# A four-layer convolution block on eight cores: load, first norm and spline in one stage, mixing with 64 stationary columns, spreads on GpSimd

## The chip, the cores and the metric

One Trainium2 chip, all eight of its cores. Each core takes two of the sixteen images and runs the same program; nothing is exchanged between cores. The metric is device time in microseconds of the slowest core, and the time of a kernel is the median of its runs.

## The reference

The input is 16 images of 256 x 256 pixels and 32 channels, in float32. Four layers follow one another, each of the form x + layer(groupnorm(x)), with 16 groups of two channels:

```
x = x + spline(gn(x))    # layer 0: cubic B-splines, 8 bases per channel, weights W
x = x + relu(modes1(gn(x)) + gn(x) @ W1.T + b1)
                         # layer 1: DCT over width, real FFT over height, keep 32 x 32 modes,
                         # mix channels with a complex 32 x 32 matrix for each mode, transform back
x = x + scan(gn(x))      # layer 2: rows in order, each row added to the one before, a 5-tap convolution, relu
x = x + gelu(modes3(gn(x)) + gn(x) @ W3 + b3)
                         # layer 3: 2-D FFT, 16 x 16 modes, complex mixing, transform back
```

## The kernel before

The two images of a core stay on the chip in `X`, 128 partitions (4 column phases times 32 channels) by 2 x 16384 values. `ARENA` is the work space that every stage divides anew. A stage is a `nc.Block()`: one instruction list for each engine, ordered by semaphores written by hand, and at its end all engines wait for one another. The stages are, in order, `load_images`, `first_norm`, `spline_layer`, `forward(1)`, `mix(1)`, `inverse(1)`, `norm(2)`, `scan`, `forward(3)`, `mix(3)`, `inverse(3)`.

`load_images` brings the first image in 32 tiles: SyncE (SP) issues a transfer for each (`land`), TensorE (PE) turns it, ScalarE (ACT) copies it from PSUM to its place (L346), VectorE (DVE) takes its statistics (L362) between the small steps that build the spline's constants. Then SP and GpSimd (POOL) each issue eight copies for the first pair of chunks (`spline_fetch`, L557): a pair is 1024 columns of `X`, copied four times so that each of four lanes holds a different spline term. `first_norm` is a chain of small VectorE steps with two matmuls and a square root (L445 to L466); SP and POOL issue the second pair meanwhile. `spline_layer` goes over 64 chunks: VectorE clamps (L614, three times a chunk), ScalarE squares (L685), TensorE sums with weights (L710), VectorE adds the sums to `X`. The second image is landed and turned in this stage.

`forward` reduces an image to its low modes: at its end TensorE turns 32 blocks into eight banks of PSUM (L878), ScalarE copies five of the banks and VectorE three (L929, L813), and TensorE folds over the height (L895). `mix` multiplies each mode by its own matrix: four chunks in layer 1 and two in layer 3. For a chunk, VectorE lays out the moving columns (L995), TensorE runs for each of its modes four matmuls of 32 stationary and 8 moving columns side by side in four column groups (L1036), and ScalarE or VectorE takes the sums out (`take`, L955, L956). The weights come in pieces of 1 MB, two to a chunk in layer 1 and one in layer 3 (`fetch_weights`). `inverse` first deals the mixed modes out (L1098, L1268), makes waves from them (L1230), copies the waves into `MIXER`, whose other half VectorE fills with 32 copies of the channel weights (`spread_weights`, L1140, two instructions), and then runs 64 chunks of four matmuls (L1255). GpSimd fills the moving tiles (L1193) and stages chunks (L1155).

In float32 every matmul but the transposes stands in the trace as two records, each with its own weight load (PEld).

Of the kernel before, what the change touches and what calls it, by code (L numbers as in the profile page):

```python
# [12 lines left out]
P = 128  # L13
# [3 lines left out]
def build_program(nc, x, grid, spline_w, r_pack, w1t, b1, w2, b2, k_pack, w3, b3,  # L17
# [4 lines left out]
    ACT = mybir.ActivationFunctionType  # L22
# [17 lines left out]
    with ctx:  # L40
# [240 lines left out]

        def x_tile(n):
            return X[:, n * CH:(n + 1) * CH]
# [18 lines left out]
        def load_images():  # L302

            turned, copied = S("turned"), S("tile_in_place")
            BANKS = 8

            with nc.Block() as block:
                @block.gpsimd
                def _(eng):
                    for t in (wc, vms):  # L310
                        eng.memset(t[:, :], 0.0).then_inc(c_cleared, 1)
                    for dst, src in const_loads:
                        eng.dma_start(dst, src).then_inc(c_loaded, 16)

                    eng.wait_ge(c_cleared, 2)
                    for dst, src in block_loads:
                        eng.dma_start(dst, src).then_inc(c_loaded, 16)
                    spline_places(eng)
                    eng.wait_ge(S("places_made"), 1)
                    eng.wait_ge(c_loaded, 16 * (len(const_loads) + len(block_loads)))  # L320
                    eng.wait_ge(copied, TILES - 1)
                    spline_fetch(eng, range(1), 1)

                @block.sync
                def _(eng):
                    for dst, src in knot_loads:
                        eng.dma_start(dst, src).then_inc(S("knots_loaded"), 16)
                    eng.dma_start(ident[:, :], c_ident).then_inc(S("ident_loaded"), 16)
                    for n in range(TILES):
                        land(eng, n)  # L330
                    eng.wait_ge(copied, TILES - 1)
                    spline_fetch(eng, range(1), 0)

                @block.tensor
                def _(eng):
                    eng.wait_ge(S("ident_loaded"), 16)
                    for n in range(TILES):
                        if n >= BANKS:
                            eng.wait_ge(copied, n - BANKS + 1)
                        turn_tile(eng, n, n % BANKS).then_inc(turned, 1)  # L340

                @block.scalar
                def _(eng):
                    for n in range(TILES):
                        eng.wait_ge(turned, n + 1)
                        eng.activation(x_tile(n), PS[:, n % BANKS, :], ACT.Copy).then_inc(copied, 1)  # L346

                @block.vector
                def _(eng):
                    tiles, links = iter(range(TILES)), iter(range(1000))  # L350

                    def every_second():

                        if next(links) % 2:
                            measure()

                    def measure():

                        n = next(tiles, None)
                        if n is not None:  # L360
                            eng.wait_ge(copied, n + 1)
                            eng.bn_stats(stats[:, n * 6:n * 6 + 6], x_tile(n))  # L362

                    for _ in range(FIRST_MEASURED):
                        measure()
                    spline_constants(eng, every_second)
                    for _ in range(TILES):
                        measure()
# [21 lines left out]
        def fetch_weights(eng, layer, n):  # L390

            pack = r_pack if layer == 1 else k_pack
            if n >= len(PIECE):
                eng.wait_ge(*pieces_mixed(layer, n - len(PIECE) + 1))
            i, part = divmod(n, PARTS_K[layer])
            src = pack[i].rearrange("p (a k i) -> p a k i", a=4, i=C)[:, :, part * KP:(part + 1) * KP, :]
            eng.dma_start(PIECE[n % len(PIECE)].rearrange("p (a k i) -> p a k i", a=4, i=C), src)\
               .then_inc(piece_loaded(layer, n)[0], 16)
# [82 lines left out]
        def first_norm():  # L481

            sums = [PS[:, 4 + n, 0:1] for n in range(2)]
            with nc.Block() as block:
                @block.sync
                def _(eng):
                    spline_fetch(eng, range(1, 2), 0)
                    for n in range(TILES, TILES + AHEAD // 2):
                        land(eng, n)

                @block.gpsimd
                def _(eng):
                    spline_fetch(eng, range(1, 2), 1)

                @block.vector
                def _(eng):
                    first_norm_vector(eng, 0, sums)

                @block.tensor
                def _(eng):  # L500
                    for n in range(2):
                        first_norm_tensor(eng, 0, sums, n)
# [1173 lines left out]
```

## Time and profile before

| | us |
|---|---|
| three runs | 1164.66, 1165.06, 1168.83 |
| median | 1165.06 |
| the profiled execution, its own time | 1162.31 |
| its span on the slowest core, core 7 | 1160.5 |
| load and first norm, to the first clamp | 0 to 63.4 |
| spline | 63.4 to 449.1 |
| forward, mixing, inverse of layer 1 | 449.1 to 517.5, to 553.5, to 662.3 |
| norm and scan | 662.3 to 981 |
| forward, mixing, inverse of layer 3 | 981 to 999.3, to 1011.1, to 1160.5 |

The profiled execution is 1.8 us longer than its span, which is what lies before the first and behind the last instruction. It stands 2.75 us below the median of the runs. Stage ends are read from the timeline, where an engine's wait before its first instruction of a stage is put down to the program's branch between blocks (PEq or POOLq with the line of a `nc.Block()`).

### The profile page before, as it was taken

To read this page: it belongs to the slowest core of one execution; us is meant where nothing else is said; L and a number is where in the kernel's file an instruction comes from. 1 tells how busy PE (TensorE), PEld (TensorE's weight loads), DVE (VectorE), ACT (ScalarE), POOL (GpSimd) and SP (SyncE) were. 2 spreads that over 40 slices of the span, in tenths; PEclk is the share of its full clock that TensorE was granted. 3 is DMA by queue.
4 is the path that set the end of the run, shared out by engine and by line. 5 is a ranking of instruction groups with operands and counts; after the bars stand their busy time and mean duration, and the time that the engine had idled before them with its cause. 6 is when DMAs were issued, how large, how long until landed. Compare 5 with 4: busy or idle time off the path is not lost. (4 is left out here: it accounts for less than half of the span.)

```text
span 1160.5 us, 24241 instructions; the slowest of 8 cores (1155.6 to 1160.5 us)
## 1 busy us (share of the span) xinstructions
PE 1025.6 (88%) x9858; PEld 519.3 (45%) x9858; DVE 891.8 (77%) x1567; ACT 820.3 (71%) x927; POOL 569.0 (49%) x676
## 2 busy tenths in 40 slices
PE   5369999999999999954688899999999998579998
PEld 4223233322222224744455555555555554456665
DVE  5669999998999998963879835555555556797787
ACT  3379999999999996631899544455544552388898
POOL 6224555655576640000878424444444444298674
PEclk9779999999999999985798999999999998689999
DMA  7778888777787862024000020000000000013334
GB/s 235 190 186 222 210 220 222 187 176 196 167 203 176 196 148 73 1 92 132 7 1 1 1 86 1 1 1 1 2 1 2 1 1 1 3 56 117 120 120 173
DMA packets 51870, 113.94 MB, mean 98 GB/s; under 512 B 13952, under 2 KB 14464, under 8 KB 51504
## 3 DMA queue, kind: packets, MB, share of 16 engines
q1 hardware_dynamic: 38640, 78.24, 24.0%
q0 software_dynamic: 13120, 34.16, 12.5%
q8 instruction: 78, 1.28, 0.4%
q14 instruction: 32, 0.26, 0.1%
HBM read 28.47 MB, written 16.78 MB: 39 GB/s over the span
## 5 line engine op out<-in xcount | busy, mean ns | idle before, releaser
L685 ACT ACTIVATE arena<-arena,spline_knots 128x2048 f32<-128x2048 f32 x192 | 367.1, 1998 | 14.9 <-DVE arena L614 14.9
L710 PE MATMUL ps<-arena,w_taps 128*32 128x512 f32 x3072 | 357.9, 600 | 18.2 <-ACT arena L685 16.0
L557 POOL DMA_DIRECT2D arena<-images x256 | 213.0, 840 | 192.5 <-DVE arena L614 165.6
L614 DVE TENSOR_SCALAR arena<-arena,spline_knots 128x2048 f32<-128x2048 f32 x192 | 256.5, 1342 | 25.7 <-PE ps L710 11.3
L1524 POOL TENSOR_TENSOR images<-images,arena 64x256 f32<-64x256 f32 (+1 forms) x192 | 133.5, 695 | 190.2 <-ACT arena L1497 180.1
L710 PEld LDWEIGHTS ps<-arena,w_taps 128*32 128x32 f32 x3072 | 88.8, 109 | 266.2 <-issue 174.6
L1465 DVE SCALAR_TENSOR_TENSOR arena<-ps,small,arena 128x128 f32<-128x128 f32 (+1 forms) x256 | 90.1, 352 | 128.2 <-PE ps L1585 127.6
L1585 PE MATMUL ps<-arena,w_taps 128*128 128x130 f32 (+1 forms) x1024 | 182.4, 301 | 2.5 <-DVE arena L1465 0.4
L1585 PEld LDWEIGHTS ps<-arena,w_taps 128*128 128x128 f32 x1024 | 133.4, 190 | 99.6 <-DVE arena L1465 99.6
L1155 POOL COPY arena<-images 64x512 f32<-64x512 f32 x128 | 156.6, 1256 | 38.2 <-PE ps L1255 37.2
L1497 ACT ACTIVATE arena<-ps,small 128x520 f32<-128x520 f32 x64 | 44.6, 697 | 152.9 <-DVE arena L1465 149.4
L1255 PE MATMUL ps<-arena 128*64 128x256 f32 x1024 | 138.6, 411 | 6.8 <-ACT arena L1268 5.4
L1572 PE MATMUL ps<-pad_cols,pad_rows 64*128 64x390 bf16 x456 | 112.7, 326 | 0.0
L1483 ACT ACTIVATE arena<-images,row_shift,row_scale 128x256 f32<-128x256 f32 x189 | 106.3, 595 | 5.0 <-PEq L522 4.1
L1268 ACT ACTIVATE arena<-images 64x512 f32<-64x512 f32 x96 | 99.1, 1084 | 1.3 <-PE ps L1255 1.0
L1268 ACT ACTIVATE arena<-ps 64x512 f32<-64x512 f32 (+1 forms) x108 | 89.3, 838 | 8.1 <-PE ps L1230 4.7
L1255 PEld LDWEIGHTS ps<-arena 128*64 128x64 f32 x1024 | 72.3, 145 | 46.5 <-issue 9.9
L1310 DVE TENSOR_TENSOR images<-images,arena 128x512 f32<-128x512 f32 x64 | 75.7, 1204 | 20.1 <-ACT arena L1291 20.1
L1313 DVE SCALAR_TENSOR_TENSOR images<-ps,small,images 128x512 f32<-128x512 f32 x64 | 50.8, 794 | 15.5 <-PE ps L1255 15.4
L1230 PE MATMUL ps<-w_inverse,spectrum_stage 32*64 32x64 f32 x1024 | 33.9, 300 | 29.3 <-ACT arena L1268 9.4
L298 PE MATMUL ps<-ident,images 128*128 128x128 f32 x256 | 45.2, 319 | 14.3 <-DMA images<-in_x 14.0
L1448 DVE STREAM_TRANSPOSE arena<-images 128x256 f32<-128x256 f32 x128 | 55.5, 434 | 0.3 <-POOL images L1524 0.3
(196 smaller groups left out, 1096.8 us busy)
## 6 DMA issues: line engine op xcount, KB each, us to landing
arena<-images SPq DMA_DIRECT2D x256, 128.0 KB, 4.5
arena<-images POOLq DMA_DIRECT2D x256, 128.0 KB, 4.6
images<-in_x SPq DMA_DIRECT2D x64, 256.0 KB, 6.2
out<-arena SPq DMA_DIRECT2D x64, 256.0 KB, 2.0
arena<-in_r_pack SPq DMA_DIRECT2D x8, 1024.0 KB, 6.8
arena<-in_k_pack SPq DMA_DIRECT2D x2, 1024.0 KB, 8.6
w_taps<-in_w SPq DMA_DIRECT2D x40, 4.0 KB, 1.7
w_forward<-in_c_dw POOLq DMA_DIRECT2D x1, 128.0 KB, 3.2
```

What stands on the lines that cost most here:

```text
L557: eng.dma_start(PAIR[k % 2][lane * C:(lane + 1) * C, q * 2 * SC:(q + 1) * 2 * SC], X[q * C:(q + 1) * C, k * 2 * SC:(k + 1) * 2 * SC])\
L614: eng.tensor_scalar(SQ[n % 4].rearrange("p (q n) -> p q n", q=Q), u, ktab[:, at + d:at + d + 1], ktab[:, at + 3 + d:at + 4 + d], ALU.max, ...
L685: eng.activation(SQ[n % 4], SQ[n % 4], ACT.Square, bias=ktab[:, at + 6 + d:at + 7 + d]).then_inc(squared, 1)
L710: last = eng.matmul(PS[q * C:(q + 1) * C, i % 3 * 2 + part, :], diag[:, at:at + C], SQ[n % 4][:, q * SC:(q + 1) * SC], start=(d == 0), sto ...
L1155: copy(MOVING[n % len(MOVING)][k][OF_X[k]], columns(n)[OF_X[k]].rearrange("p h j -> p j h")).then_inc(staged_at(k, n)[0], 1)
L1255: last = eng.matmul(bank(n)[OF_X[k], :, jj], MIXER[k][:, n % CPI * 2 + jj, :], MOVING[n % len(MOVING)][k][:, jj, :], start=True, stop=True)
L1268: return eng.activation(dst, src, ACT.Copy)
L1465: eng.scalar_tensor_tensor(v, product((h - 1) % H), bias_neg2[:, :], z, ALU.max, ALU.add)\
L1483: ins = eng.activation(dst, src, ACT.Identity, bias=row_shift[half, e:e + 1], scale=row_scale[half, e:e + 1])
L1524: return eng.tensor_tensor(x, x, r[half, parity, :, :, shift:shift + J], ALU.add)
L1572: eng.matmul(PS[:, 5, 0:6 * JS].rearrange("p (r b j) -> p r b j", r=3, b=B), pad_rows[:, :], pad_cols[:, :].rearrange("p (b j) -> p b j", ...
L1585: last = eng.matmul(product(h), w, v, start=(shift == 1 and d == 0), stop=(d == 1))
```

## The change

The first three stages become one block, so that no engine waits there for the others' lists to end; inside it, each engine waits on semaphores alone. SP and GpSimd issue the first pair once 26 tiles are in place instead of 31, and go on with the second pair at once. Mixing uses two matmuls of 64 stationary and 16 moving columns where it used four of 32 and 8: two quarters share a matmul, and of its output `take` reads the half that belongs together. The weights are packed to match on the host, in one run of 8 KB per partition. A filler (`keep_busy`) is a 128 x 128 by 512 matmul into an unused bank; fillers stand around the first norm's matmuls, at the end of `forward`, ahead of, between and behind the pieces of the mixing, and around the first waves. The two spreads at the start of `inverse` move from VectorE to GpSimd, inside `mix`. Of the eight turned banks ScalarE now copies six in layer 1 and all eight in layer 3; the last bank goes to PSUM bank 0 instead of 3, and TensorE waits for ScalarE's first copy there and no longer for the end of the norm's chain; in layer 3 the norm's matmuls stand at blocks 16, 24 and 31 instead of 12, 20 and 24, and ScalarE no longer waits for the norm's statistics.

```diff
+        def keep_busy(eng, bank, times, cols=CH):
+            for _ in range(times):
+                eng.matmul(PS[:, bank, 0:cols], ident[:, :], X[:, 0:cols], start=True, stop=True)
@@ SyncE and GpSimd, end of the load @@
-                    eng.wait_ge(copied, TILES - 1)
+            eng.wait_ge(copied, 26)
@@ the one block: tensor @@
+                    load_tensor(eng)
+                    eng.wait_ge(c_loaded, ALL_CONSTS)
+                    eng.wait_ge(copied, TILES)
+                    keep_busy(eng, 7, 1)
+                    first_norm_tensor(eng, 0, first_sums, 0)
+                    keep_busy(eng, 7, 1)
+                    first_norm_tensor(eng, 0, first_sums, 1)
+                    keep_busy(eng, 7, 6)
@@ forward @@
-            turned_bank = (0, 1, 2, 4, 5, 6, 7, 3)
+            turned_bank = (0, 1, 2, 4, 5, 6, 7, 0)
+            BY_ACT = {1: 6, 3: 8}[layer]
-                        if layer == 3 and c in (12, 20, 24):
+                        if layer == 3 and c in (16, 24, 31):
-                            eng.wait_ge(S(f"norm_chain_{layer}"), NORM_LINKS[layer])
+                            eng.wait_ge(vt_a, acts_before + 1)
+                    keep_busy(eng, 5, 2 if layer == 1 else 1)
-                        eng.wait_ge(S("norm_chain_3"), 2)
-                    for b in range(5):
-                        if b == (0 if layer == 1 else 3):
+                    for b in range(BY_ACT):
+                        if b == (0 if layer == 1 else 6):
@@ mix @@
+        def spread_first(eng, k):
+            half, columns = (slice(0, P // 2), slice(P // 2, P))[k], slice(k * P // 2, (k + 1) * P // 2)
+            at = k * J * (P // 2)
+            dst = ARENA[half, at:at + J // 2 * (P // 2)].rearrange("p (j m) -> p j m", m=P // 2)
+            return eng.tensor_copy(dst, wcs[half, columns].unsqueeze(1).broadcast_to([P // 2, J // 2, P // 2]))
+                @block.gpsimd
+                def _(eng):
+                    for k in range(2):
+                        if layer == 1:
+                            eng.wait_ge(*pieces_mixed(layer, (4, 6)[k]))
+                        elif k:
+                            eng.wait_ge(*pieces_mixed(layer, 1))
+                        spread_first(eng, k).then_inc(S(f"weights_spread_of_{layer}"), 1)
+                    keep_busy(eng, 5, 2 if layer == 1 else 1)
-                                for a in range(4):
-                                    last = eng.matmul(PS[a * C:(a + 1) * C, u, k * 8:(k + 1) * 8], w[:, a * KP + kk, :],
-                                                      stage[u][:, :, k * 4 + a], start=True, stop=True)
+                                for b in range(2):
+                                    last = eng.matmul(PS[b * 64:(b + 1) * 64, u, k * 16:(k + 1) * 16],
+                                                      w[:, (2 * kk + b) * 64:(2 * kk + b + 1) * 64],
+                                                      stage[u][:, :, k * 4 + 2 * b:k * 4 + 2 * b + 2],
+                                                      start=True, stop=True)
+                            if n + 1 < nchunk * parts:
+                                keep_busy(eng, 5, 1, 512)
+                    keep_busy(eng, 5, 2)
@@ inverse @@
+                    keep_busy(eng, 7, 1)
                     eng.wait_ge(dealt, 4)
                     make_waves(range(WAVES), range(CG))
+                    keep_busy(eng, 7, 3)
-                    for k in range(2):
-                        spread_weights(eng, k, 0)
```

SyncE, from the last tiles of the first image to the third pair; `arena<-images` is a copy of a pair, `images<-in_x` a tile. Before:

```order
L291 DMA images<-in_x 128x512 [waits turned] x16
L557 DMA arena<-images 32x1024 [waits tile_in_place]
L557 DMA arena<-images 32x1024 x7
L307 UNCONDITIONAL_BRANCH
L485 UNCONDITIONAL_BRANCH [waits barrier_Pool_Activation_PE_DVE_SP_release]
L557 DMA arena<-images 32x1024 x8
L291 DMA images<-in_x 128x512 [waits turned] x4
L484 UNCONDITIONAL_BRANCH
L586 UNCONDITIONAL_BRANCH [waits barrier_Pool_Activation_PE_DVE_SP_release]
L291 DMA images<-in_x 128x512 [waits turned] x4
L557 DMA arena<-images 32x1024 [waits clamped]
```

and now:

```order
L296 DMA images<-in_x 128x512 [waits turned] x16
L534 DMA arena<-images 32x1024 [waits tile_in_place]
L534 DMA arena<-images 32x1024 x15
L296 DMA images<-in_x 128x512 [waits turned] x8
L534 DMA arena<-images 32x1024 [waits clamped]
```

The two barriers between the first pair, the second pair and the tiles of the second image are gone; the order of the transfers is the same.

TensorE in the first mixing stage, one row for each run of matmuls of one shape (stationary columns x moving columns). Before:

```order
L1036 MATMUL ps<-spectrum_stage,arena 32x8 [waits weights_0,spectrum_ready]
L1036 MATMUL ps<-spectrum_stage,arena 32x8 x63
L1036 MATMUL ps<-spectrum_stage,arena 32x8 [waits weights_1]
L1036 MATMUL ps<-spectrum_stage,arena 32x8 x63
L1036 MATMUL ps<-arena 32x8 [waits weights_2,spectrum_ready]
```

and now, with the fillers in L285:

```order
L285 MATMUL ps<-images,ident 128x512 x2
L1055 MATMUL ps<-spectrum_stage,arena 64x16 [waits weights_0,spectrum_ready]
L1055 MATMUL ps<-spectrum_stage,arena 64x16 x31
L285 MATMUL ps<-images,ident 128x512
L1055 MATMUL ps<-spectrum_stage,arena 64x16 [waits weights_1]
L1055 MATMUL ps<-spectrum_stage,arena 64x16 x31
L285 MATMUL ps<-images,ident 128x512
L1055 MATMUL ps<-arena 64x16 [waits weights_2,spectrum_ready]
```

A piece of weights is now 32 matmuls instead of 64, and a filler follows each piece but the last, which two follow.

GpSimd, from the end of the first forward stage into the inverse. Before:

```order
L789 MEMSET arena 128x1024 [waits v_turned]
L770 UNCONDITIONAL_BRANCH
L1178 UNCONDITIONAL_BRANCH [waits barrier_Pool_Activation_PE_DVE_SP_gather]
L1181 MEMSET w_taps 128x512
L1193 COPY arena<-h_inverse 64x512 [waits taps_cleared]
```

and now:

```order
L791 MEMSET arena 128x1024 [waits v_turned]
L772 UNCONDITIONAL_BRANCH
L989 UNCONDITIONAL_BRANCH [waits barrier_Pool_Activation_PE_DVE_SP_gather]
L941 COPY arena<-wc_scaled 64x2048 [waits pieces_mixed] x2
L982 UNCONDITIONAL_BRANCH
L1202 UNCONDITIONAL_BRANCH [waits barrier_Pool_Activation_PE_DVE_SP_gather]
L1205 MEMSET w_taps 128x512
L1217 COPY arena<-h_inverse 64x512 [waits taps_cleared]
```

The two spreads of 64 x 2048 stand in the mixing stage now, behind the fourth and the sixth piece of weights.

## Rows read from the trace of the kernel before

**Rows 1.** The page of the whole run: head, and busy time of each engine.
```profile
span 1160.5 us, 24241 instructions; the slowest of 8 cores (1155.6 to 1160.5 us)
...
PE 1025.6 (88%) x9858; PEld 519.3 (45%) x9858; DVE 891.8 (77%) x1567; ACT 820.3 (71%) x927; POOL 569.0 (49%) x676
```

**Rows 2.** Timeline, 35 to 64: start, length, engine, line, operation, count, wait before.
```profile
35.48 0.60 ACT L346 ACTIVATE images<-ps 128x512 f32<-128x512 f32 x1 [0.40 <-PE ps L298]
...
39.36 5.44 DVE L362 BATCH_NORM_STATS2 stats<-images 128x6 f32<-128x512 f32 x9
...
40.00 20.86 SPq L557 DMA_DIRECT2D arena<-images  x16
...
51.70 1.02 DVE L445 BATCH_NORM_AGGREGATE small<-stats 128x2 f32<-128x192 f32 x1 [6.91 <-PEq L307]
...
63.40 5.12 DVE L614 TENSOR_SCALAR arena<-arena,spline_knots 128x2048 f32<-128x2048 f32 x4 [5.69 <-PEq L484]
```

**Rows 3.** The page: ScalarE's costliest group; spread copies, size and landing.
```profile
L685 ACT ACTIVATE arena<-arena,spline_knots 128x2048 f32<-128x2048 f32 x192 | 367.1, 1998 | 14.9 <-DVE arena L614 14.9
...
arena<-images SPq DMA_DIRECT2D x256, 128.0 KB, 4.5
```

**Rows 4.** Timeline of TensorE in the first mixing stage.
```profile
520.27 2.52 PE L1036 MATMUL ps<-spectrum_stage,arena 128*32 128x8 f32 x171 [5.76 <-DVE spectrum_stage L995]
...
526.33 1.30 PE L1036 MATMUL ps<-spectrum_stage,arena 128*32 128x8 f32 x83 [3.55 <-issue]
...
530.44 1.89 PE L1036 MATMUL ps<-arena 128*32 128x8 f32 x128 [2.22 <-issue]
...
549.57 1.36 PE L1036 MATMUL ps<-arena 128*32 128x8 f32 x86 [1.56 <-issue]
```

**Rows 5.** The page, DMA queues: the queue that carries TensorE's instructions.
```profile
q8 instruction: 78, 1.28, 0.4%
```

**Rows 6.** Busy time in a stretch of the first mixing; then clock, DMA share, GB/s.
```profile
517.80:528.00 10.20, 4.18 (x296) 4.09 (x299) 4.34 (x22) 0.27 (x2) 0.00 (x0) 0.50 0.93 298
```

**Rows 7.** Timeline: steady spline matmuls; wave matmuls inside the third layer's inverse.
```profile
77.64 5.36 PE L710 MATMUL ps<-arena,w_taps 128*32 128x512 f32 x48
...
1025.04 1.20 PE L1230 MATMUL ps<-w_inverse,spectrum_stage 32*64 32x64 f32 x32
```

**Rows 8.** The chain that ended last: start, length, what.
```profile
1039.66 1.01 PE ps L1255 x8
```

**Rows 9.** Groups of TensorE by shape: the fillers behind the first inverse.
```profile
L1263 PE MATMUL ps<-images,ident 128*128 128x512 f32 x14 | 6.3, 600 | 0.0
```

**Rows 10.** Timeline, 503 to 568: end of the first forward stage, start of the inverse.
```profile
503.88 1.89 DVE L813 COPY arena<-ps 128x512 f32<-128x512 f32 x3 [1.01 <-PE ps L878]
...
555.85 3.07 DVE L1140 COPY arena<-wc_scaled 64x2048 f32<-64x2048 f32 x2
...
558.24 3.67 ACT L1268 ACTIVATE arena<-ps 64x512 f32<-64x512 f32 x4 [2.34 <-PE ps L1230]
...
563.91 3.65 PE L1255 MATMUL ps<-arena 128*64 128x256 f32 x16
```

**Rows 11.** GpSimd's groups, 1011 to 1013.3 and 1013.4 to 1016.4.
```profile
L1193 POOL COPY arena<-h_inverse 64x512 f32<-64x512 f32 x3 | 2.5, 840 | 18.2 <-POOLq L973 18.1
...
L1193 POOL COPY arena<-h_inverse 64x512 f32<-64x512 f32 x3 | 3.9, 1288 | 0.3
```

**Rows 12.** Timeline, 981 to 1022: third layer, forward, mixing and inverse.
```profile
981.17 3.81 DVE L410 BATCH_NORM_AGGREGATE small<-spectrum_stage 128x2 f32<-128x384 f32 x2 [1.79 <-PEq L1419]
...
981.17 2.80 PE L878 MATMUL ps<-ident,arena 128*128 128x128 f32 x12 [0.97 <-PEq L1419]
...
991.94 3.61 PE L895 MATMUL ps<-h_forward,arena 128*32 128x32 f32 x232 [0.88 <-DVE arena L813]
...
1003.71 2.66 ACT L955 ACTIVATE arena<-ps 32x64 f32<-32x64 f32 x24 [4.78 <-PE ps L1036]
...
1021.62 3.49 PE L1255 MATMUL ps<-arena 128*64 128x256 f32 x16 [0.17 <-DVE arena L1155]
```

More of the change, by code:

```diff
@@ L300, in turn_tile @@
             return last
[L302 to L320, printed above, removed]
-                    eng.wait_ge(copied, TILES - 1)
[L322 to L368, printed above, removed]
@@ new lines, in load_scalar, with load_vector, every_second, measure @@
+        def load_scalar(eng):
+            for n in range(TILES):
+                eng.wait_ge(turned, n + 1)
+                eng.activation(x_tile(n), PS[:, n % BANKS, :], ACT.Copy).then_inc(copied, 1)
+        def load_vector(eng):
+            tiles, links = iter(range(TILES)), iter(range(1000))
+            def every_second():
+                if next(links) % 2:
+                    measure()
+            def measure():
+                n = next(tiles, None)
+                if n is not None:
+                    eng.wait_ge(copied, n + 1)
+                    last = eng.bn_stats(stats[:, n * 6:n * 6 + 6], x_tile(n))
+                    if n == TILES - 1:
+                        last.then_inc(S("first_measured"), 1)
+            for _ in range(FIRST_MEASURED):
+                measure()
+            spline_constants(eng, every_second)
+            for _ in range(TILES):
+                measure()
@@ L479, in first_norm_scalar @@
             eng.activation(gstd[:, e:e + 1], geps[:, e:e + 1], ACT.Sqrt).then_inc(S(f"first_norm_act_{e}"), 1)
[L481 to L502, printed above, removed]
-                @block.scalar
-                def _(eng):
-                    first_norm_scalar(eng, 0)
         def norm_tensor(eng, layer, sums, n):
@@ L569, in spline_layer @@
             sums = [PS[:, 6 + n, 0:1] for n in range(2)]
+            first_sums = [PS[:, 4 + n, 0:1] for n in range(2)]
             NORM_AT = NSC // 2 - 4
@@ L587, in _ @@
                 def _(eng):
+                    load_sync(eng)
+                    spline_fetch(eng, range(1, 2), 0)
+                    for n in range(TILES, TILES + AHEAD // 2):
+                        land(eng, n)
                     rest = iter(range(TILES + AHEAD, 2 * TILES))
@@ L810, in _ @@
                     norm_vector(eng, layer, sums)
-                    for b in range(5, 8):
+                    for b in range(BY_ACT, 8):
                         eng.wait_ge(vturn, before * 8 + b + 1)
@@ L882, in _ @@
                     per = KM // 4
-                    eng.wait_ge(vt_a, (before + 1) * 5)
-                    eng.wait_ge(vt_d, (before + 1) * 3)
+                    eng.wait_ge(vt_a, acts_before + BY_ACT)
+                    if BY_ACT < 8:
+                        eng.wait_ge(vt_d, dves_before + 8 - BY_ACT)
                     for e in range(2):
```

64 lines of the change are left out of this document (50 added, 14 removed).

## The prediction, on record before the run

> **What bounds the kernel now.** I read the page first, then the timeline at each place that the change touches, then busy time and clock in those stretches. No engine fills the span: TensorE, the busiest, has 88% [rows 1], and each stage has its own limit. The question is which wait ends last at the edges between stages, where the change works.
>
> At the start, VectorE's last statistics of the first image end at 39.36 + 5.44 = 44.80, but the norm's first step stands at 51.70, after 6.91 us of waiting for the end of the block; the norm's chain ends at 63.40 - 5.69 = 57.71, and the first clamp waits again for the end of a block [rows 2]. What holds both blocks open is SyncE: it issues the sixteen copies of the first two pairs from 40.00 on, 20.86 us, 1.30 us each [rows 2]. In the spline itself ScalarE has 192 squares of 1.998 us, 384 us, and waits only 14.9 us in all [rows 3]; its length does not depend on when it starts.
>
> In the first mixing TensorE runs 1024 records from 520.27 to 549.57 + 1.36 = 550.93, 30.66 us. The records come in bursts at 2.52 / 171 = 14.7 ns each, and between bursts stand waits of 1.6 to 3.6 us put down to nothing but "issue"; the later bursts are 128 records apart [rows 4]. The instruction queue has 78 transfers of 1.28 MB in all [rows 5]; TensorE's 9858 matmuls and 9858 weight loads [rows 1] over 78 are 253 instructions a transfer, and 128 records with their loads are 256. So I read the gaps as waits for instructions, one transfer for 128 records, and 30.66 / 8 = 3.8 us a transfer. TensorE's granted clock is 0.50 there, 1.2 GHz [rows 6].
>
> **Term 1, one block at the start.** Two barriers go. SyncE's wait is now for 26 tiles: the 26th copy ends at 35.48 + 0.60 = 36.08 [rows 2]. Eight copies at 1.30 us are issued by 46.5 and land 4.5 us later [rows 3], at 51.0. The norm can start at 44.8 and takes what it took, 57.71 - 51.70 = 6.0 us: 50.8. The fillers between its two matmuls can add 0 to 0.9 us. Earlier copies share the transfers with the last five tiles; those could come late by some us, but VectorE measures nine tiles in a row until 44.8, and that hides it. The first clamp then stands at about 51.4 instead of 63.40: **12.0** us saved (10.5 to 12.5). Queued behind on SyncE are the second pair (issued by 57, needed two chunks, 12 us, after the first) and the tiles of the second image; all move with it. Six fillers ahead of the first spline matmul cost 5 to 11 us of TensorE, hidden under the chain's end, the first clamp (5.12 / 4) and the first square (2.0); at the half clock some 2 us stick out, and the spline's four buffers take most of that.
>
> **Term 2, mixing in layer 1.** Half the matmuls, twice as wide: 128 records a chunk instead of 256. What such a record costs no row shows. From below: steady spline matmuls give 5.36 / 48 = 112 ns for 512 columns in four column groups, 0.87 ns per column and group [rows 7]; eight inverse matmuls of 64 stationary columns, two groups, take 1.01 us [rows 8] where streaming gives 4 x 256 x 0.87 = 0.89, so 15 ns more for each; 16 columns stream in 7, together 22 ns. From above: the waves, also 64 stationary columns, take 1.20 / 32 = 38 ns each [rows 7]. I take 30, between the two. A filler is two records, 6.3 / 7 = 0.90 us [rows 9], and 0.12 for coming back to two groups. A chunk is 128 x 30 ns + 2 x 1.02 = 5.9 us; four chunks less one filler 22.5 us. The instructions, 526 records, need 4.1 transfers, 15.7 us, and no longer bind. **8.2** saved; 4.0 at 38 ns, 16 if instructions bind again. Fillers before the first chunk may make it late (0 to 1.1): **-0.4**. The pieces of weights are fetched five ahead and at 298 GB/s [rows 6] a piece takes 3.5 us against 2.9 of TensorE, so they should not be late by more than a filler.
>
> **Term 3, smaller edges.** VectorE copies two banks instead of three at 1.89 / 3 us ahead of the first fold [rows 10], ScalarE one more in the same time: **0.3** (0 to 0.6). In the inverse of layer 1 VectorE's wave copies begin when its two spreads end, 555.85 + 3.07 = 558.92, ScalarE's at 558.24 [rows 10]: 0.7. The first sixteen large matmuls take 3.65 us at the half clock [rows 10] against 2 x 1.01 [rows 8]; at most 1.6, of which staging gives back most; 0.3. Together **1.0** (0.5 to 2.0). In layer 3 the same two are 0.8, and up to 1.5 of 3.49 [rows 12], where TensorE is later on the chain that ended last [rows 8]: **1.5** (0.8 to 2.5). In its forward stage ScalarE and the second half of the turns waited for the statistics, 981.17 + 3.81 = 984.98; now sixteen turns instead of twelve at 2.80 / 12 = 0.23 us lie beside them, and copies run along. My count puts the fold at 990.8 instead of 991.94: **1.1** (0.6 to 1.4). In the mixing of layer 3 ScalarE's 24 copies [rows 12] follow the first chunk, whose 64 records of 30 ns take what 128 of 14.7 took: 0.
>
> **Term 4, the spreads on GpSimd.** They were 3.07 us of VectorE [rows 10]. In layer 1 they stand behind the fourth and sixth piece, with chunks to spare. In layer 3 the first starts with the block, beside VectorE's laying out of chunk 0, which is on the path. Beside VectorE's copies a GpSimd fill took 1.288 us instead of 0.840 [rows 11], so the two slow each other. What VectorE loses lies between nothing and the whole spread, 64 x 2048 like VectorE's 1.5 us one, which GpSimd does no faster, say 2.4: I take **-0.8**. The Trainium skill ("SBUF — State Buffer", section "Who interferes with whom") says that VectorE's two-port copies and GpSimd share one port pair under an exclusive lock: whoever comes second stands still for the other's whole instruction. The slower fills agree with a conflict. By that rule the layer 3 term would be the whole spread, some 1.6 us worse than the sum below.
>
> **Sum.** 12.0 + 8.2 - 0.4 + 0.3 + 1.0 + 1.5 + 1.1 - 0.8 = 22.9. The profiled execution took 1162.3 us, so 1139.4; the median of the runs stands 2.75 us above it, so **1142** for the runs.
>
> **Rivals.** *Instructions bind again* (fast mixing): loads of 64 columns hide, a record costs near 15 ns, and the mixing saves 16: 1134. For it: 14.7 ns holds at 32 columns, whatever streams. Against it: both 64-column rows are slower.
>
> *The mixing gains nothing because the clock stays at its half level*: fillers at 1.8 us, records at 40 ns; a chunk is 9.0, four less one filler 33.9, a loss of 3.3 instead of 8.2, and the 1.0 of warmer inverses goes too: 1154. For it: the clock was at 0.50 throughout this stretch though TensorE counted as busy for 41% of it [rows 6]. Against it: full-width fillers are what the mixing had none of.
>
> *The gaps are not instructions.* The gaps sum to 30.66 - 1024 x 14.7 ns = 15.6 us. If they stay and the records cost 30 ns, the mixing takes 38.1: 1158. For it: no row names their cause. Against it: their spacing of 128 records and the size of the queue's transfers. The Trainium skill ("Runtime: NRT & Kernel Launch", section "Instruction fetch mechanics") has the next block fetched while the present one runs, and the crossing mostly hidden; by that rule this rival would be the likely one. The trace agrees with the page's block of 256 instructions, and its gaps say that the hiding fails for such short matmuls.
>
> *Slower*: one mechanism, that two column groups do not overlap their weight loads, so that the waves' 38 ns in four concurrent tiles becomes 76 in two. Then a chunk is 128 x 76 + 2040 ns = 11.8 us, the mixing 46.0, 15.4 lost instead of 8.2 saved, and the first chunk of layer 3 takes 4.9 us instead of 1.9: 1142 + 23.6 + 3.0 = 1169. It decides from 70 ns on, where 0.576 us lost per ns eats the 22.9. For it: the waves' pitch is the only row with a short moving side. Against it: the inverse's 127 ns a record leaves no room for 76 unhidden.
>
> **How the numbers follow.** 60% for the forecast (1136 to 1150), 13% fast mixing, 12% half clock, 8% gaps that stay, 5% slower records, 2% that the start gives less than half (1149). The range 1130 to 1154 runs from the best ends of all terms (12.5 + 15.6 + 0.6 + 2.0 + 2.5 + 1.4, 34.6) to a mixing that gains nothing; the cases above it hold under 2 in 10. A measurement of this kernel can tell about 0.5%, 5.8 us, from no change: faster takes in all cases up to 1158, though not the last one wholly, 0.91; same 0.05; slower 0.04.
>
> **What would show it.** First clamp near 51.4 and no wait of VectorE for a branch before it; the spline still near 386 us long. In the first mixing 512 matmul records instead of 1024, about 30 ns apart, clock 1.00, no issue gap over 1 us, and 22 to 23 us from first to last. VectorE's wave copies beside ScalarE's. The forecast is wrong if the clock stays at 0.50 in the mixing, if a chunk takes over 7 us, or if the first pair lands after 53.

## The result, and the profile after the change

The changed kernel takes 1145.03 us (median of 4 runs, 1143.20 to 1146.22), the kernel before 1165.15 beside it: a ratio of 0.9828, 95% interval 0.9813 to 0.9843. That is 20.1 us of the 22.9 forecast, 3 us above the predicted 1142 and inside the range. In some executions of these kernels the cores of one die show a lower clock and take some per cent longer (1222.64 us in one of the changed kernel); the times given here are medians of the others. The profiled execution took 1146.22 us, on core 1. Head, engines and the queue of TensorE's instructions answer to [rows 1, 5]:

```profile
span 1144.3 us, 23074 instructions; the slowest of 8 cores (1133.1 to 1144.3 us)
...
PE 1068.6 (93%) x9286; PEld 539.5 (47%) x9286; DVE 887.1 (78%) x1559; ACT 822.9 (72%) x931; POOL 576.5 (50%) x680
...
q8 instruction: 74, 1.21, 0.4%
```

TensorE is busier with fewer matmuls: half the mixing's records are gone, and fillers came in. The cores now differ by 11.2 us instead of 4.9. So I measure stages as the mean over the eight cores of the two profiled executions, between the same marks in both (the first clamp, the first mixing record, and so on). They add up to the mean span, which fell from 1159.1 to 1139.7, by 19.4 us:

| stretch | before, us | after, us | saved | forecast |
|---|---|---|---|---|
| start to first clamp | 62.2 | 51.6 | 10.7 | 12.0 |
| first to last clamp of the spline | 376.1 | 374.2 | 1.9 | 0 |
| last clamp to first mixing record | 80.8 | 79.9 | 1.0 | -0.1 |
| mixing of layer 1, first to last record | 31.6 | 23.3 | 8.3 | 8.2 |
| end of that to the last large matmul of its inverse | 103.4 | 103.5 | -0.1 | 1.0 |
| from there to the statistics of layer 3 | 326.8 | 326.1 | 0.7 | 0 |
| statistics to the fold's end, layer 3 | 15.8 | 13.8 | 2.0 | 1.1 |
| fold's end to first mixing record, layer 3 | 3.9 | 5.7 | -1.8 | -0.8 |
| mixing of layer 3 | 5.8 | 8.7 | -2.9 | 0 |
| end of that to the last large matmul of layer 3 | 145.4 | 144.9 | 0.5 | 1.5 |
| behind that, to the end of the span | 7.2 | 8.1 | -0.9 | 0 |

Three groups of rows show where the numbers come from. First the start on core 1, the latest of all, as in [rows 2] (start, length, engine, line, operation, count, wait before):

```profile
37.95 0.60 ACT L349 ACTIVATE images<-ps 128x512 f32<-128x512 f32 x1 [0.41 <-PE ps L303]
38.57 17.65 SPq L534 DMA_DIRECT2D arena<-images  x16
39.16 7.80 POOL L534 DMA_DIRECT2D arena<-images  x16 [17.91 <-ACT images L349]
40.67 5.44 DVE L365 BATCH_NORM_STATS2 stats<-images 128x6 f32<-128x512 f32 x9
46.15 1.02 DVE L449 BATCH_NORM_AGGREGATE small<-stats 128x2 f32<-128x192 f32 x1
52.43 0.36 DVE L470 TENSOR_TENSOR w_taps<-channel_eye,stats 128x192 f32<-128x192 f32 x1
54.98 5.12 DVE L604 TENSOR_SCALAR arena<-arena,spline_knots 128x2048 f32<-128x2048 f32 x4 [2.19 <-DMA arena<-images]
```

Both barriers are gone: the norm's first step follows the statistics at once, where it had waited 6.91 us. But here the 26th copy ends at 38.55, 2.5 us later than in [rows 2], the statistics at 46.11, and the first clamp waits 2.19 us more for the pair of tiles. On the other cores the first clamp stands between 49.8 and 54.5, and on all eight it is the pair that releases it, after a wait of 0.4 to 2.2 us.

Then the first mixing, TensorE alone, as in [rows 4], and busy time, clock and DMA in two stretches of it, as in [rows 6] (PE, weight loads, VectorE, ScalarE, GpSimd, then clock, DMA share, GB/s):

```profile
509.13 1.95 PEld L1055 LDWEIGHTS ps<-spectrum_stage,arena 128*64 128x64 f32 x64 [1.35 <-DVE spectrum_stage L1013]
509.13 2.04 PE L1055 MATMUL ps<-spectrum_stage,arena 128*64 128x16 f32 x64 [0.52 <-DVE spectrum_stage L1013]
511.11 1.13 PE L285 MATMUL ps<-images,ident 128*128 128x512 f32 x2
512.16 2.04 PE L1055 MATMUL ps<-spectrum_stage,arena 128*64 128x16 f32 x64
...
530.35 2.04 PE L1055 MATMUL ps<-arena 128*64 128x16 f32 x64
...
508.00:524.00 16.00, 15.48 (x332) 11.22 (x330) 8.13 (x37) 1.72 (x8) 1.90 (x1) 1.00 0.72 254
524.00:533.00 9.00, 9.00 (x199) 6.88 (x199) 4.79 (x16) 2.27 (x11) 1.91 (x1) 1.00 0.01 2
```

A piece and its filler stand 3.03 us apart, 64 records take 2.04, so 32 ns each; the clock is at its full level, 2.4 GHz, and no wait for "issue" is left. The weight loads fill 1.95 of the 2.04 us: the record is about as long as its load.

The instruction queue in the mixing, before (core 7, 520 to 551) and now (core 1, 508 to 533), in transfers, MB and share:

```profile
q8 instruction: 8, 0.13, 1.7%
```

```profile
q8 instruction: 4, 0.07, 1.0%
```

Before, one such transfer of 16 KB stands ahead of each of the seven waits of [rows 4]: every burst begins 1.3 to 1.6 us behind the end of one. So the waits for "issue" are waits for instructions.

Last, layer 3 between fold and inverse, and the same kind of stretches there:

```profile
976.69 1.13 PE L285 MATMUL ps<-images,ident 128*128 128x512 f32 x2
978.43 1.88 POOL L941 COPY arena<-wc_scaled 64x2048 f32<-64x2048 f32 x1 [5.45 <-SPq L982]
978.46 2.35 DVE L1004 TENSOR_TENSOR arena<-arena,small 32x1 f32<-32x1 f32 x4 [0.30 <-PEq L772]
978.46 1.10 PE L285 MATMUL ps<-images,ident 128*128 128x512 f32 x2 [0.64 <-PEq L772]
980.84 1.49 DVE L1013 TENSOR_SCALAR spectrum_stage<-arena,small 64x64 f32<-64x64 f32 x8
982.38 3.60 PE L1055 MATMUL ps<-spectrum_stage,arena 128*64 128x16 f32 x64 [2.83 <-DVE spectrum_stage L1013]
985.91 2.08 PE L285 MATMUL ps<-images,ident 128*128 128x512 f32 x2
987.92 3.60 PE L1055 MATMUL ps<-arena 128*64 128x16 f32 x64
...
978.00:980.00 2.00, 1.10 (x2) 0.30 (x2) 1.70 (x3) 0.02 (x1) 1.57 (x1) 1.00 0.01 4
980.00:982.00 2.00, 0.00 (x0) 0.00 (x0) 1.91 (x11) 0.00 (x0) 0.31 (x1) 1.00 0.00 0
982.00:986.00 4.00, 3.62 (x65) 3.58 (x65) 3.92 (x13) 0.00 (x0) 0.00 (x0) 0.50 0.02 4
```

GpSimd's spread starts 0.03 us ahead of VectorE's four tiny additions, which take 2.35 us here and 0.63 when the spread is moved (below). TensorE has nothing to do from 979.56 to 982.38, and when the first chunk comes the clock is at its half level, 1.2 GHz: 64 records take 3.60 us, 56 ns each. These are the 1.8 and the 2.9 us that the table loses.

### The profile page after: what moved, and what is told of

It reads as the page before. It is cut to its first block and busy times, and to the rows that moved or that the text cites. A ratio compares the mean times of both kernels' runs of the same rounds, so it can differ in the third digit from the quotient of the medians.

```text
span 1144.3 us, 23074 instructions; the slowest of 8 cores (1133.1 to 1144.3 us)
## 1 busy us (share of the span) xinstructions
PE 1068.6 (93%) x9286; PEld 539.5 (47%) x9286; DVE 887.1 (78%) x1559; ACT 822.9 (72%) x931; POOL 576.5 (50%) x680
## 5 line engine op out<-in xcount | busy, mean ns | idle before, releaser
L604 DVE TENSOR_SCALAR arena<-arena,spline_knots 128x2048 f32<-128x2048 f32 x192 | 256.1, 1338 | 19.4 <-PE ps L710 13.3
L1281 PE MATMUL ps<-arena 128*64 128x256 f32 x1024 | 140.9, 416 | 6.8 <-ACT arena L1294 6.2
L303 PE MATMUL ps<-ident,images 128*128 128x128 f32 x256 | 44.7, 323 | 16.4 <-DMA images<-in_x 15.6
L1239 PE MATMUL ps<-ident,images 128*128 128x128 f32 x256 | 54.3, 336 | 0.4 <-DVE images L1336 0.2
```

The costliest lines, as they stand in the source:

```text
L604: eng.tensor_scalar(SQ[n % 4].rearrange("p (q n) -> p q n", q=Q), u, ktab[:, at + d:at + d + 1], ktab[:, at + 3 + d:at + 4 + d], ALU.max, ...
L1281: last = eng.matmul(bank(n)[OF_X[k], :, jj], MIXER[k][:, n % CPI * 2 + jj, :], MOVING[n % len(MOVING)][k][:, jj, :], start=True, stop=True)
```

## The experiments

Theory: the start gives its gain by itself; the first mixing was bound by its instructions' transfers and needs half the records and the clock both; layer 3 loses to two separate things, VectorE standing still beside GpSimd, and the clock. Rivals: the fillers (the clock) alone made the mixing's gain, or the wider stationary alone; the 56 ns of layer 3 are not the clock.

**The start alone.** Everything else is put back: 32 stationary columns, no fillers in the mixing and the inverse, VectorE's spreads, the old banks of turns.

```diff
-            turned_bank = (0, 1, 2, 4, 5, 6, 7, 0)
-            BY_ACT = {1: 6, 3: 8}[layer]
+            turned_bank = (0, 1, 2, 4, 5, 6, 7, 3)
+            BY_ACT = 5
...
-                    keep_busy(eng, 7, 3)
...
+                    for k in range(2):
+                        spread_weights(eng, k, 0)
```

> The kernel before with the one block at the start alone (its fillers included), everything else as before. If the start's gain lasts, the first clamp comes 10 to 11 us earlier on the mean of the cores, the spline keeps its length, and the time is about 1153, some 12 us under before. Rival: the spline is paced by transfers and gives the gain back: the last clamp at the old time and 1160 to 1165.

Measured 1152.48 us, ratio 0.9892 (0.9873 to 0.9911) to 1164.14 of before: 11.7 us by the median. First clamps stand at 50.9 in the mean, the spline takes 374.6, the first mixing 31.9 as before. On core 6, its slowest:

```profile
35.38 17.92 SPq L535 DMA_DIRECT2D arena<-images  x16
...
52.47 5.12 DVE L605 TENSOR_SCALAR arena<-arena,spline_knots 128x2048 f32<-128x2048 f32 x4 [2.91 <-DMA arena<-images]
```

From the first issue to the first clamp, released by the pair, are 17.1 us.

**32 stationary columns, with the fillers.** The rest is the changed kernel; only the mixing's matmuls, and the packing of its weights, are as before.

```diff
-                                for b in range(2):
-                                    last = eng.matmul(PS[b * 64:(b + 1) * 64, u, k * 16:(k + 1) * 16],
-                                                      w[:, (2 * kk + b) * 64:(2 * kk + b + 1) * 64],
+                                for a in range(4):
+                                    last = eng.matmul(PS[a * C:(a + 1) * C, u, k * 8:(k + 1) * 8], w[:, a * KP + kk, :],
```

> The changed kernel with the mixing matmuls of before (32 stationary, 8 moving columns, four a mode) and all fillers kept. If transfers of instructions bound the old mixing, 1038 records need 8.1 transfers of 3.8 us: the mixing of layer 1 takes 30 to 32 us though its clock is 1.00, and the kernel is about 7.5 us slower than the changed one, 1152. If the half clock bound it, it takes 22 us or less, and the kernel is as fast as the changed one, 1145.

Measured 1152.02 us, 0.9895 (0.9877 to 0.9912). TensorE in its first mixing, and two stretches:

```profile
508.18 1.26 PE L1055 MATMUL ps<-spectrum_stage,arena 128*32 128x8 f32 x128 [0.52 <-DVE spectrum_stage L1013]
509.37 1.13 PE L285 MATMUL ps<-images,ident 128*128 128x512 f32 x2
510.43 0.36 PE L1055 MATMUL ps<-spectrum_stage,arena 128*32 128x8 f32 x19
513.35 1.09 PE L1055 MATMUL ps<-spectrum_stage,arena 128*32 128x8 f32 x109 [2.56 <-issue]
...
518.27 1.68 PE L1055 MATMUL ps<-arena 128*32 128x8 f32 x112 [2.14 <-issue]
...
510.00:514.00 4.00, 1.44 (x100) 0.92 (x100) 0.00 (x0) 0.00 (x0) 0.00 (x0) 1.00 0.64 170
514.00:518.00 4.00, 2.14 (x70) 0.99 (x60) 1.74 (x8) 1.71 (x8) 0.00 (x0) 0.63 0.76 234
```

At the full clock 128 records take 1.26 us, 10 ns each, and then TensorE stands 2.56 us at "issue", still at 1.00; from there on the bursts begin 4.9, 4.6 and 4.4 us apart. With a filler's two records counted, the waits lie 128 records apart as in [rows 4] (112 + 2 + 14 between two of them), and each of the five ends 1.2 to 1.5 us behind a transfer of the instruction queue. The mixing is 31.1 us in the mean, not 23.3: the fillers alone give 0.5 us.

But the clock doesn't stay up here. On this core it is at 0.50 from 518 to 530, behind the first two waits; there a filler takes 2.08 us and the waits shrink to 0.54 and 0.38. In the mean over the cores TensorE's waits inside the stage fall from 16.4 us to 6.9, and fillers take their place. What 32 columns would take at the full clock throughout, this run doesn't show. A record of 64 columns (32 ns) costs more than two of 32 (20 ns); what it wins is half the instructions.

In layer 3, with the same fillers, 32 columns take 5.6 us in the mean where 64 take 8.7: at the half clock 128 narrow records last 1.89 us on this core, and 64 wide ones 3.60 in the changed kernel. There the wide form by itself loses.

**64 columns, without the mixing's fillers** (all four of them out, ahead, between and behind).

```diff
-                            if n + 1 < nchunk * parts:
-                                keep_busy(eng, 5, 1, 512)
-                    keep_busy(eng, 5, 2)
```

> The changed kernel without the fillers at the end of forward and in the mixing. If the fillers hold the clock, it falls to 0.50 and a record costs the 56 ns that it took at that clock in layer 3 of the changed kernel: 512 records 28.7 us against 23.3, about 5 us slower, 1150. If fillers are only ballast, 512 records of 31 ns take 16 us, or as long as the weights need to arrive, 18 to 20, and the kernel is 3 to 5 us faster, 1141.

Measured 1148.67 us, 0.9876 (0.9836 to 0.9916). One chunk, its weight loads, and a stretch:

```profile
507.85 6.91 PEld L1053 LDWEIGHTS ps<-spectrum_stage,arena 128*64 128x64 f32 x128 [5.99 <-DVE spectrum_stage L1012]
507.85 7.01 PE L1053 MATMUL ps<-spectrum_stage,arena 128*64 128x16 f32 x128 [5.75 <-DVE spectrum_stage L1012]
...
508.00:518.00 10.00, 10.00 (x190) 10.00 (x192) 3.31 (x16) 1.71 (x8) 0.00 (x0) 0.50 0.67 227
```

No wait is left, but the clock stays at its half level though TensorE never stops, and 128 records take 7.01 us, 55 ns each; the mixing is 27.5 us on every core. Halving the instructions is worth 4 us of the 8.3, the clock the other 4, and the fillers pay only once the instructions are halved. In layer 3, where the fillers stand in the same half clock, the mixing is shorter without them: 7.0 us against 8.7.

**Layer 3: GpSimd's first spread behind the first chunk** (and its second behind the second).

```diff
-                        elif k:
-                            eng.wait_ge(*pieces_mixed(layer, 1))
+                        else:
+                            eng.wait_ge(*pieces_mixed(layer, 1 + k))
```

> The changed kernel with the first spread of layer 3 waiting for the first piece to be mixed and the second for the second piece. If GpSimd's spread held VectorE's four small additions (2.35 us instead of 0.63), they fall back to 0.6 us and the mixing of layer 3 starts 1.7 us earlier; if the longer wait also cost TensorE its clock there, its records fall from 56 to 31 ns and 3 us more are saved: 1143.3, or 1140. Rival: the additions are long for another reason, and nothing changes: 1145.

Measured 1142.93 us, 0.9813 (0.9796 to 0.9830).

```profile
976.22 0.63 DVE L1004 TENSOR_TENSOR arena<-arena,small 32x1 f32<-32x1 f32 x4 [0.30 <-PEq L772]
976.22 1.10 PE L285 MATMUL ps<-images,ident 128*128 128x512 f32 x2 [0.65 <-PEq L772]
978.43 3.60 PE L1055 MATMUL ps<-spectrum_stage,arena 128*64 128x16 f32 x64 [1.11 <-DVE spectrum_stage L1013]
```

The additions are back at 0.63 us and the fold's end to the first record at 4.0, 1.7 less. TensorE now stands for 1.11 us ahead of the first record; 64 records still take 3.60 us on this core, and the stage stays at 7.9 in the mean (5.1 on one core, where the clock was at 1.00).

**Layer 3: more fillers.** Two behind the fold and four ahead of the first chunk instead of one and one; and, in a second kernel, two and two together with the late spread.

```diff
-                    keep_busy(eng, 5, 2 if layer == 1 else 1)
+                    keep_busy(eng, 5, 2 if layer == 1 else 2)
...
-                    keep_busy(eng, 5, 2 if layer == 1 else 1)
+                    keep_busy(eng, 5, 2 if layer == 1 else 4)
```

> The changed kernel with more fillers around layer 3's mixing: two instead of one behind the forward stage, four instead of one ahead of the first chunk, so that TensorE does not stand idle for some 3 us there. If the half clock is what makes layer 3's mixing long: granted clock 1.00, records some 31 ns apart instead of 56, 64 records in 2.0 us instead of 3.6, the mixing 5.2 to 6 us instead of 7.7 to 9.3, and the whole 2 to 3 us shorter, 1142 to 1143. If 56 ns is the price of the records beside the spread on GpSimd or of something else: the clock may rise, the 3.6 us stay, 1145. If the extra fillers only come late: the first chunk starts up to 1.1 us later, 1145 to 1146.

> Both repairs of layer 3: the first spread of GpSimd behind the first chunk (alone it gave 1142.9), and two fillers instead of one on either side of the stage's start. If the lock and the half clock are two separate costs they add: fold to first record 3.9 us, mixing 5.2 to 6 us instead of 7 to 9.2, 1140. If the clock is not the cause: 1143.

Fillers alone: 1143.20 us, 0.9813 (0.9799 to 0.9827). Both: 1141.54 us, 0.9797 (0.9781 to 0.9813). First the kernel with the fillers alone (core 5), then the one with both (core 2):

```profile
979.38 3.67 PE L285 MATMUL ps<-images,ident 128*128 128x512 f32 x8 [0.30 <-PEq L772]
979.38 2.35 DVE L1004 TENSOR_TENSOR arena<-arena,small 32x1 f32<-32x1 f32 x4 [0.80 <-PEq L772]
983.30 2.04 PE L1055 MATMUL ps<-spectrum_stage,arena 128*64 128x16 f32 x64 [0.25 <-DVE spectrum_stage L1013]
...
980.00:984.00 4.00, 3.75 (x32) 1.73 (x31) 3.88 (x16) 0.00 (x0) 1.23 (x1) 1.00 0.01 2
```

```profile
978.82 0.63 DVE L1004 TENSOR_TENSOR arena<-arena,small 32x1 f32<-32x1 f32 x4 [0.82 <-PEq L772]
981.03 2.04 PE L1055 MATMUL ps<-spectrum_stage,arena 128*64 128x16 f32 x64 [0.25 <-DVE spectrum_stage L1013]
984.06 2.04 PE L1055 MATMUL ps<-arena 128*64 128x16 f32 x64
```

With TensorE kept busy the clock is at 1.00 and 64 records take 2.04 us again; the mixing of layer 3 is 5.1 us on all eight cores, 3.7 less than in the changed kernel, while VectorE still stands still beside the spread in the first of the two. So the 56 ns were the clock, and the two losses are separate. They add only in part: the mean spans over the runs are 1139.7 (changed), 1137.1 (late spread), 1137.1 (fillers) and 1136.2 (both). The late spread alone had already taken 0.8 us off the mixing (7.9 against 8.7), and the extra fillers cost 0.4 us at the block's edge. Behind the last record the first large matmul of the inverse then comes 0.8 us (fillers) and 1.0 us (both) later than the 13.4 us of the changed kernel: VectorE is still transposing the first chunk and begins to take out the second only at 989.49, ScalarE at 988.43 (core 5, fillers).

**The start: GpSimd's half of the second pair waits for both halves of the first.**

```diff
                     eng.wait_ge(copied, TILES)
+                    for queue in range(2):
+                        eng.wait_ge(S(f"spread_{queue}_0"), 128)
                     spline_fetch(eng, range(1, NSC // 2), 1)
```

> The changed kernel, but GpSimd issues the copies of the second pair only when both halves of the first pair have landed. If the first clamp stands late on some cores (up to 55.0 us where most have 50 to 52) because the two pairs share the transfers: the latest first clamp falls to about 52, and the slowest core gains 1 to 3 us, 1142 to 1144. If the first pair is late for another reason (SyncE's own issue, the tiles still being loaded): clamps as before, 1145; if the second pair then comes late, the second clamp waits and it is 1146 to 1149.

Measured 1147.56 us, 0.9855 (0.9837 to 0.9873). On core 7, its slowest:

```profile
35.12 14.12 SPq L534 DMA_DIRECT2D arena<-images  x16
...
47.67 7.98 POOL L534 DMA_DIRECT2D arena<-images  x8 [8.01 <-DMA arena<-images]
48.57 5.12 DVE L606 TENSOR_SCALAR arena<-arena,spline_knots 128x2048 f32<-128x2048 f32 x4
...
63.22 1.35 DVE L606 TENSOR_SCALAR arena<-arena,spline_knots 128x2048 f32<-128x2048 f32 x1 [5.95 <-DMA arena<-images]
```

The first clamps stand between 48.6 and 50.5 on all cores and none waits for the pair; from SyncE's first issue to GpSimd's release by the landing are 12.6 us, against 16.4 in the changed kernel's core 1 and 17.1 above. The landings themselves lie 12.0 to 13.5 us behind the first issue on the eight cores, against 15.8 to 16.8 in the changed kernel. So sharing the transfers with GpSimd's half of the second pair is what made the first late. But that half then comes 5.95 us late here, and the spline takes 378.4 instead of 374.3 on this core. What is saved at the first clamp is given back at the seventh.

**The same wait, for GpSimd's own half only, with both repairs of layer 3; and the changed kernel again beside it.**

```diff
                     eng.wait_ge(copied, TILES)
+                    eng.wait_ge(S("spread_1_0"), 128)
```

> Both repairs of layer 3 (two fillers on either side, first spread behind the first chunk), and GpSimd's copies of the second pair wait for GpSimd's own half of the first pair, which lands some 2 to 3 us ahead of the other half, so the second pair need not come late as it did with a wait for both halves. If sharing of the transfers makes the first pair late and the second has room: first clamps near 50 us on all cores, second pair on time, 1139.5 to 1141. If the second pair has no room: a wait of 1 to 3 us at the ninth clamp, 1142 to 1145.

> The changed kernel once more, without an edit, as the measure for the two kernels run beside it: 1143 to 1146, ratio 0.9828 as before, mean span over the cores some 1139.7.

Measured 1141.18 us, 0.9787 (0.9772 to 0.9802), against 1145.29, 0.9832 (0.9805 to 0.9859), for the changed kernel on the same chip. It is the fastest version measured, but its interval overlaps that of the two repairs alone. Its first clamps stand at 50.0 in the mean (48.5 to 52.4), but the spline takes 375.4, and its mean span, 1135.6, is within 0.6 us of that of the two repairs without the wait. The gain is that of layer 3; whether the wait adds to it these runs don't tell.

**The inverses without fillers.**

```diff
-                    keep_busy(eng, 7, 1)
...
-                    keep_busy(eng, 7, 3)
```

> The changed kernel without the fillers around the waves of both inverses (one ahead, three behind). If the inverse is paced by ScalarE's laying out of the next moving operands and not by TensorE's clock: same time within 1 us of the changed kernel, 1144 to 1146. If the warm clock is what the inverses gained: 1.5 to 2.5 us slower, 1147.

Measured 1148.05 us, but one of its four runs took 1159.70 and the interval is 0.9824 to 0.9932, which tells nothing; the profiles tell more. A stretch of the first inverse, on core 1, without the fillers and then in the changed kernel run beside it:

```profile
540.00:550.00 10.00, 9.43 (x96) 5.83 (x92) 7.00 (x11) 9.90 (x11) 8.67 (x8) 0.87 0.07 10
```

```profile
540.00:550.00 10.00, 7.97 (x114) 5.54 (x116) 6.55 (x11) 9.92 (x11) 9.88 (x10) 1.00 0.07 9
```

The clock is 0.87 instead of 1.00, and ScalarE, which lays out the next moving operands, is busy 9.9 of 10 us either way. The first large matmul stands 2.1 us later in the second kernel, at 541.71; from 542 to 552 its clock is 1.00 and ScalarE busy 9.93 us. From first to last large matmul layer 1 takes 90.4 us without fillers and 91.0 with, layer 3 131.4 and 130.8. A warm TensorE there is worth nothing that shows.

## Why the prediction was right, and where it was not

**Term 1, the start (12.0; 10.7 to the first clamp and 1.9 in the spline).** The mechanism held: the norm follows the statistics, and SyncE's issue no longer holds it. The step that failed is the landing of the first pair. I let it land 14.9 us behind SyncE's first issue (51.0 against 36.08), by SyncE's pace of issue and the 4.5 us of [rows 3], and let the second pair cost nothing. It lands 15.8 to 16.8 us behind in the changed kernel, 12.0 to 13.5 where GpSimd's half of the second pair is held back, and 11.3 to 11.6 in the kernel before, which has no second pair beside it. So 14.9 was too long for one pair and too short for two at once, and that the errors nearly cancel is luck. (SyncE's 1.30 us a copy held the wait between two blocks; up to the eighth copy it was 1.23.) The forecast's own sign of being wrong, a landing after 53, is met on two cores, at 54.9 and 54.5. Core 1 had its own tiles late besides (38.55 against 36.08), so its clamp fell by only 8.3 us. That the spline got 1.9 us shorter I had not counted, and I can't say what shortened it: it holds in the kernel with the start alone (374.6 against 376.1).

**Term 2, mixing in layer 1 (8.2; 8.3).** 32 ns a record against 30 taken, 3.03 us a piece against 2.9, 23.3 us against 22.5 in all (the kernel before took 31.6 in the mean where its slowest core had 30.66). That 8.3 meets 8.2 is partly luck, as my 22.5 was 0.8 us short and my 30.66 was 0.9 us short. The rival *gaps are not instructions* is out: the waits lie 128 records apart with the fillers' records counted, each ends 1.2 to 1.6 us behind a transfer of the instruction queue, they stay with 256 records a chunk, at a clock of 1.00 too, and go with 128, at either clock. The Trainium skill's block of 256 instructions ("Runtime: NRT & Kernel Launch", section "Instruction fetch mechanics") fits these waits, its "mostly hidden" does not: 2.56 us stand uncovered. *Fast mixing* is out by the weight load, 30 ns for 64 columns; its 16 should have been 15.0 besides, 30.66 less the 15.7 us of transfers. *Slower records* is out as a rule (it wanted 76 ns), yet at the half clock 55 ns come near it. *The clock stays at its half level* is what the kernel without fillers shows: 27.5 us, better than the 33.9 that I gave it, as it has no fillers to pay for. The Trainium skill ("TensorE: Matmul & The Clock Gate", section "LDWEIGHTS (loading the stationary operand)") has a load last its columns over 1.2, by which 64 take an estimated 53 ns. The half clock's 54 ns (6.91 us / 128) agree; at the full clock the trace has 30 (1.95 / 64), and the measurement decides.

**Term 3, edges (forecast 0.3 + 1.0 + 1.5 + 1.1).** In layer 3 the start of the fold came 1.9 us earlier (8.5 instead of 10.5 us behind the statistics), more than the 1.1 counted (1.6 in the changed kernel's second profile). The inverses missed: the first large matmul stands 9.6 us behind the deal instead of 10.1 in layer 1, 9.5 instead of 10.5 in layer 3, as the wave copies side by side would have it, but the part that I gave to warmer matmuls is nothing, and layer 1 gives its 0.5 back. I had taken TensorE for the limit there from the chain that ended last; ScalarE's 9.9 of 10 us say otherwise for the start of layer 1's inverse. In layer 3's, VectorE and GpSimd are busy 10.00 of 10 us and TensorE 9.25, at a clock of 1.00 (1015 to 1025, core 1), so what limits it stays open.

**In the mixing of layer 3, "0" (-2.9).** This is the term that failed most. I used the record's price at the full clock where nothing kept TensorE busy: one filler on each side of the stage's edge does not cover the 2.8 us while VectorE lays out the first chunk. The experiments with fillers show it: 2.04 against 3.60 us for the same 64 records. And "64 records take what 128 took" set a full-clock price against the 14.7 ns of the half clock; at one clock it holds at neither: 3.60 against 1.89 us at the half, 2.04 against 1.26 at the full.

**Term 4 (-0.8; -1.8).** The first spread stops VectorE for its whole length. The additions that start 0.03 us behind it end 0.50 us after it ends (980.81 against 980.31), about the time that they take alone. The Trainium skill ("SBUF — State Buffer", section "Who interferes with whom") says just this of an instruction of VectorE with two inputs in SBUF beside one of GpSimd that reads it: the second stands still for the first one's whole length. By this rule the sum would have been 1.6 us worse, some 0.6 us too much. I weighed it and took a third of the spread, 0.8 of 2.4 us, beside a row of GpSimd's fills [rows 11] that were slowed by half; the runs have the wait whole.

In all, of the 3.5 us between the forecast and the mean over the cores, layer 3's mixing and its edge took 3.9, the inverses 2.1, the start 1.3 and the tail behind the last matmul 0.9; the spline, the stretch ahead of the first mixing, the scan between the layers and the forward stage gave 4.6 more than counted, the mixing of layer 1 0.1. So 8.2 us of misses met 4.7 that I had not counted: that the total came as near as 3.5 is in part luck. The tail is long on four cores alone (8.7 to 9.2 us against 7.2); on one of them ScalarE's last copy waits 2.18 us for a transfer of the output, on the others its cause stays open.

## What to carry to other kernels

When TensorE's waits are put down to "issue" between bursts of 128 matmuls, count instructions: wider stationary tiles can pay there even when a wide one costs more than two narrow ones, and here fillers paid only after that. In layer 3, at the half clock, the wide ones lost. A price per record holds for one clock; before using it in another stage, look at what TensorE does in the microseconds ahead of it. And an instruction moved to GpSimd to be off the path belongs behind the short VectorE work on that path, not beside it.

## What the runs showed of the hardware

A record of 64 stationary and 16 moving columns in FP32 lasts about as long as its weight load: 32 ns at 2.4 GHz, 55 at 1.2 GHz; one of 32 and 8 columns in four groups 10 ns at 2.4 GHz and 15 at 1.2 GHz. TensorE's instructions come in transfers of 16 KB, one for 128 such records with their loads, and where TensorE waits for one, its next burst begins 1.2 to 1.6 us behind the end of the transfer. Such bursts follow each other 4.4 to 4.9 us apart while weights are being fetched at 174 to 234 GB/s (32 columns with fillers), and 3.45 to 3.57 us apart behind that, at 3 to 8 GB/s (the kernel before). And a stream of 64-column records that never pauses ran at the half clock for 27 us, while the same records with full-width fillers between them ran at the full one.
